# Graph layers, 2048 nodes on one core: pieces of units 3 to 6 gathered ahead and staged in memory, first layer's additions thirteen row blocks later

## The edit

GpSimd, after the gathers of the first unit, gathers the pieces for units 3 to 6 (`STAGED`, numbered 2 to 5 in the code) into the buffer `row`, which nobody uses yet. SyncE stores each of these four blocks in memory, and ScalarE's queue loads them into `listed_f` when their turn comes. In the loop GpSimd gathers only the listed rows and the feature rows for these units. VectorE waits for all four stores before its first evacuation into `row`. SyncE's own loads for the second row block come behind the stores in its order. `LAG` goes from 2 to 13: TensorE adds the first later layer's pairs thirteen row blocks later, so all but three row blocks are added after the last products.

```diff
--- before.py
+++ after.py
@@ -80,7 +80,7 @@
         self.base, self.n = self.start + turns * self.per, 0
 
 
-def graph_layers(nc, xT, x, adj, adjT, tables, theta, w0T, b0, w2, b2, w3, xw_dram, r_dram, own_dram, out):
+def graph_layers(nc, xT, x, adj, adjT, tables, theta, w0T, b0, w2, b2, w3, xw_dram, r_dram, own_dram, staged_dram, out):
     N, F = x.shape
     KB = N // P
     CW = 512
@@ -93,7 +93,8 @@
     SLOT = P
     MOST_UNITS = KB // UNIT
     assert SLOT * KB >= N - P
-    LAG = 2
+    LAG = 13
+    STAGED = range(2, 6)
     GB = 4
     NG = KB // GB
     FAR = 4096.0
@@ -124,6 +125,7 @@
         lists = sb("lists", [SLOT, KB * KB + KB, 2], U32)
         list_at, list_r = lists[:, :, 0], lists[:, :, 1]
         picks = [sb(f"picks{h}", [SLOT, UNIT, 2], U32) for h in range(2)]
+        staged_picks = sb("staged_picks", [SLOT, len(STAGED), UNIT, 2], U32)
         more_units = sb("more_units", [P, 1], U32)
         gathered = sb("gathered", [P, TOP, F], F32)
         y0 = sb("y0", [P, F], F32)
@@ -187,6 +189,7 @@
         turns = [len(range(u, KB, DEPTH)) for u in range(DEPTH)]
         xT_s = g_bc[0:F, :]
         sum_out = at[:, HI, :, bass.ts(KB - 1, P)]
+        staged_f = row[:, :].rearrange("p (s b c) -> p s b c", b=UNIT, c=P)
         own_in, own_t, own_f = [listed_f[:, h, :] for h in range(2)], listed_f[:, 2, :], listed_f[:, 3, :]
         own_pair = [listed[:, 1 + h] for h in range(2)]
         tri = listed[:, 0, HI, :]
@@ -257,6 +260,9 @@
         xw_stored = sem("xw_stored")
         pool_step = sem("pool_step")
         picked = sem("picked")
+        staged_gathered = [sem(f"staged_gathered{v}") for v in STAGED]
+        staged_loaded = [sem(f"staged_loaded{b}") for b in range(UNIT)]
+        staged_stored = [sem(f"staged_stored{v}") for v in STAGED]
         ident_ready = sem("ident_ready")
         exp_done = sem("exp_done")
         t_ready = sem("t_ready")
@@ -387,6 +393,10 @@
             own_lhs = own_l[:, :, :].rearrange("p u n -> p (u n)")
             sp.dma_start(own_lhs, own_dram[0:P, :]).then_inc(own_loaded, 16)
             sp.dma_start(own, r_dram[0:P, :]).then_inc(own_loaded, 16)
+            for s in range(len(STAGED)):
+                sp.wait_ge(staged_gathered[s], 16 * UNIT)
+                sp.dma_start(staged_dram[s * P:s * P + P, :], row[:, s * UNIT * P:(s + 1) * UNIT * P]) \
+                    .then_inc(staged_stored[s], 16)
             with sp.Fori(1, KB) as i:
                 sp.wait_ge(own_used, i)
                 sp.dma_start(own_lhs, own_dram[bass.ds(i * P, P), :]).then_inc(own_loaded, 16)
@@ -471,7 +481,10 @@
             def gather_unit(v, h):
 
                 first = isinstance(v, int) and v == 0
-                wait_apart(pool, picked, v + 1)
+                if isinstance(v, int):
+                    pool.wait_ge(picked, [1, 2 + len(STAGED)][v])
+                else:
+                    wait_apart(pool, picked, v + 1)
                 for b in range(UNIT):
                     if not first:
                         wait_apart(pool, listed_ready, v * UNIT + (b + 1 - UNIT))
@@ -490,6 +503,35 @@
                         bounds_check=N - 1, oob_is_err=False,
                     ).then_inc(r_loaded[b], 16)
 
+            def slots_of(v):
+
+                i = v // units
+                return i * KB + (v % units) * UNIT
+
+            def stage(v):
+
+                s = STAGED.index(v)
+                nc.gpsimd.tensor_copy(staged_picks[:, s], lists[:, bass.ds(slots_of(v), UNIT), :]).then_inc(picked, 1)
+                pool.wait_ge(picked, s + 2)
+                for b in range(UNIT):
+                    pool.indirect_dma_start(
+                        out=staged_f[0:SLOT, s, b, :], out_offset=None, in_=adjT,
+                        in_offset=bass.IndirectOffsetOnAxis(ap=staged_picks[:, s, b, 0:1], axis=0),
+                    ).then_inc(staged_gathered[s], 16)
+
+            def gather_rows(v):
+
+                for b in range(UNIT):
+                    if b < UNIT - 1:
+                        pool.wait_ge(slot_used[b], v)
+                    else:
+                        pool.wait_ge(tile_ready, v * CH)
+                    pool.indirect_dma_start(
+                        out=slots[0:SLOT, b].rearrange("p u n -> p (u n)"), out_offset=None, in_=r_dram,
+                        in_offset=bass.IndirectOffsetOnAxis(ap=staged_picks[:, STAGED.index(v), b, 1:2], axis=0),
+                        bounds_check=N - 1, oob_is_err=False,
+                    ).then_inc(r_loaded[b], 16)
+
             def gather_best(v, last=False):
 
                 if last:
@@ -513,11 +555,17 @@
             pool.wait_ge(tp_ready[3], KB)
             pick(0, 0)
             gather_unit(0, 0)
+            for v in STAGED:
+                stage(v)
             pick(1, 1)
             gather_unit(1, 1)
             pool.wait_ge(lists_ready, 2)
-            pick(2, 0)
-            with pool.Fori(1, units * (KB // 2)) as pair:
+            for v in STAGED:
+                gather_rows(v)
+                if v == STAGED[-1]:
+                    pick(v + 1, 0)
+                gather_best(v - 2)
+            with pool.Fori(STAGED[-1] // 2 + 1, units * (KB // 2)) as pair:
                 for h in range(2):
                     v = pair * 2 + h
                     gather_unit(v, h)
@@ -618,7 +666,11 @@
                         act.wait_ge(slot_used[b], v)
                     else:
                         act.wait_ge(tile_ready, v * CH)
-                act.wait_ge(listed_loaded[b], v * 16 + 16)
+                if isinstance(v, int) and v in STAGED:
+                    act.wait_ge(staged_loaded[b], STAGED.index(v) * 16 + 16)
+                else:
+                    before = 0 if isinstance(v, int) else len(STAGED)
+                    act.wait_ge(listed_loaded[b], v * 16 + (16 - before * 16))
                 nc.scalar.activation(listed[0:SLOT, b, HI, :], listed_f[0:SLOT, b, :], ACT.Copy,
                                      scale=t1_scaled[:, 0:1]) \
                     .then_inc(listed_hi, 1)
@@ -626,6 +678,8 @@
             def unit(v, after_first=True):
                 for b in range(UNIT):
                     split_listed(v + 1, b)
+                if isinstance(v, int) and v + 2 in STAGED:
+                    load_staged(v + 2)
                 if after_first:
                     deviation0(v - 1)
 
@@ -644,8 +698,18 @@
             act.wait_ge(gbank_ready, CH)
             for q in range(CH):
                 nc.scalar.mul(g_bc[:, bass.ts(q, CW)], G_BANKS[q][:, :], 1.0 / V_SCALE).then_inc(g_ready, 1)
-            unit(0, after_first=False)
-            with act.Fori(1, more * KB + (KB - 1)) as v:
+            def load_staged(v):
+
+                s = STAGED.index(v)
+                act.wait_ge(staged_stored[s], 16)
+                act.wait_ge(listed_ready, v * UNIT)
+                for b in range(UNIT):
+                    act.dma_start(listed_f[:, b, :], staged_dram[s * P:s * P + P, b * P:b * P + P]) \
+                        .then_inc(staged_loaded[b], 16)
+
+            for v in range(STAGED[-1]):
+                unit(v, after_first=v > 0)
+            with act.Fori(STAGED[-1], more * KB + (KB - 1)) as v:
                 unit(v)
 
             deviation0(more * KB + (KB - 2))
@@ -977,6 +1041,8 @@
                 hand_over(v)
 
             dve.wait_ge(g_ready, CH)
+            for s in range(len(STAGED)):
+                dve.wait_ge(staged_stored[s], 16)
             unit(0, after_first=False)
             with dve.Fori(1, more * KB + (KB - 1)) as v:
                 step.enter(v - 1, 10)
@@ -1383,8 +1449,9 @@
             for name, a in arrays.items()]
     xw = nc.dram_tensor("xw", (n, f), F32, kind="Internal").ap()
     r_pairs = nc.dram_tensor("r_pairs", (n, 2 * n), F16, kind="Internal").ap()
+    staged_pieces = nc.dram_tensor("staged_pieces", (4 * P, 4 * P), F32, kind="Internal").ap()
     own_pairs = nc.dram_tensor("own_pairs", (n, 2 * P), F16, kind="Internal").ap()
     out = nc.dram_tensor("out", (n, f), F32, kind="ExternalOutput").ap()
-    graph_layers(nc, *args, xw, r_pairs, own_pairs, out)
+    graph_layers(nc, *args, xw, r_pairs, own_pairs, staged_pieces, out)
     r = run_bass_kernel_spmd(nc, [arrays], core_ids=[0])
     return r.results[0]["out"]
```

## The program it belongs to

```python
def _L0_gnn_ref(x, A, theta, W, b, k):          # k = 4
    S = _laplacian(A)
    S = _poly(S, theta)                         # I + t0 S + t1 S @ S
    S = _laplacian(S)
    rank = jnp.argsort(jnp.argsort(-S, axis=-1), axis=-1)
    S = S * jnp.where(rank < k, 1.0, 0.0)       # the four largest of each row
    return (S @ x) @ W.T + b
...
x = _layernorm(x + _L0_gnn_ref(x, adj, theta, W, b, 4))
x = _layernorm(x + _L1_gnn_ref(t, x, adj))      # 1 - 0.1 x - 0.01 sum(x * (adj @ x))
x = _layernorm(x + _L2_gnn_ref(x, adj, W, b))   # concat(x, mean of neighbours) @ W, relu, unit norm
x = _layernorm(x + _L3_gnn_ref(x, adj, weight)) # (adj @ x) @ weight
```

## The kernel as it stood

| | |
|---|---|
| median of three runs | 528.27 us (527.14 to 532.58) |
| profiled execution | 526.2 us |
| its span in the trace | 524.4 us |
| PE busy / DVE / ACT / POOL in the span | 77% / 70% / 30% / 52% |
| loop of row blocks | about 176 to 420 us |
| mean granted TensorE clock | 0.832 of full |
| DMA share of the page's loop slices | mostly 0.8 to 0.9 |

### Profiler output for the unedited kernel

The page is one execution under the profiler, slowest core; times in us unless marked ns, Lnnn a source line. Parts: engine busy times, 40 slices in busy tenths (PEclk is TensorE's granted clock), DMA queues, the critical chain, the costliest instruction groups (busy, mean ns, idle before and its releaser), DMA issues.

```text
span 524.4 us, 14129 instructions
## 1 busy us (share of the span) xinstructions
PE 405.1 (77%) x5494; PEld 276.0 (53%) x5494; DVE 366.3 (70%) x849; ACT 156.5 (30%) x288; POOL 273.7 (52%) x336
## 2 busy tenths in 40 slices
PE   0863576668686999899989998999898924894991
PEld 0763566658586443445444444444444423893991
DVE  1664898989976355777677677677766876558746
ACT  4585879687326210111111111101111000111113
POOL 0554657657653257777777776777777250000000
PEclk9965655555555899999999999999999977897896
DMA  7979988884554399898978897889898100000001
GB/s 274 270 261 294 317 274 276 250 294 196 191 196 169 119 350 357 304 350 304 324 279 327 327 361 281 296 316 350 305 364 325 63 18 5 7 4 1 4 4 40
DMA packets 34486, 118.60 MB, mean 226 GB/s; under 512 B 13008, under 2 KB 19280, under 8 KB 21456
## 3 DMA queue, kind: packets, MB, share of 16 engines
q1 hardware_dynamic: 21120, 56.04, 32.1%
q0 software_dynamic: 13312, 61.75, 31.5%
HBM read 110.56 MB, written 18.87 MB: 247 GB/s over the span
## 4 chain that ended last, share of the span: by engine, by line
DVE 23%; DMA 20%; PE 19%; issue 16%; POOL 10%; ACT 8%; SPq 2%; DVEq 1%; POOLq 1%; ACTq 0%
DMA listed_f<-adjT,picks 7%; DMA gathered<-xw,gather_idx 5%; PE bank L1125 4%; POOL gathered L501 4%; PE bank L1126 4%; PE bank L1127 4%; DVE slots L725 4%; POOL slots L487 4%; DMA slots<-adj 3%; ACT slots L558 3%; DMA row<-adj 3%; DVE next_best L932 2%; DVE x_mem L801 2%; DMA r_pairs<-slots 2%; PE bank L1323 1%
## 5 line engine op out<-in xcount | busy, mean ns | idle before, releaser
L1182 PE MATMUL bank<-ident,slots 128*128 128x128 f16 x512 | 58.1, 305 | 53.0 <-ACT slots L558 46.6
L1125 PE MATMUL bank<-slots,listed 128*128 128x512 f16 x256 | 97.0, 379 | 0.0
L1126 PE MATMUL bank<-slots,listed 128*128 128x512 f16 x256 | 97.0, 379 | 0.0
L1127 PE MATMUL bank<-slots,listed 128*128 128x512 f16 x256 | 97.0, 379 | 0.0
L487 POOL DMA_INDIRECT slots<-r_pairs,picks x64 | 65.2, 1018 | 39.1 <-issue 18.8
L1182 PEld LDWEIGHTS bank<-ident,slots 128*128 128x128 f16 x512 | 50.3, 142 | 57.3 <-ACT slots L558 35.9
L478 POOL DMA_INDIRECT listed_f<-adjT,picks x64 | 62.4, 975 | 23.4 <-issue 16.1
L501 POOL DMA_INDIRECT gathered<-xw,gather_idx x60 | 57.4, 956 | 24.9 <-issue 14.9
L622 ACT ACTIVATE listed<-listed_f,t_scaled 128x128 f16<-128x128 f32 x64 | 24.8, 399 | 99.8 <-DMA listed_f<-adjT,picks 97.8
L1125 PE MATMUL bank<-slots,at 128*128 128x64 f16 x512 | 49.5, 197 | 2.6 <-DVE slots L1041 2.6
L877 DVE SCALAR_TENSOR_TENSOR listed<-listed_f,t_scaled,listed 128x128 f16<-128x128 f32 x64 | 21.5, 351 | 40.6 <-ACT listed L622 37.7
(11 more groups left out here) (197 smaller groups left out, 976.5 us busy)
## 6 DMA issues: line engine op xcount, KB each, us to landing
r_pairs<-slots SPq DMA_DIRECT2D x16, 1024.0 KB, 9.2
slots<-r_pairs SPq DMA_DIRECT2D x16, 1024.0 KB
slots<-adj SPq DMA_DIRECT2D x10, 1024.0 KB, 7.3
row<-adj SPq DMA_DIRECT2D x6, 1024.0 KB, 6.7
listed_f<-adjT SPq DMA_DIRECT2D x16, 64.0 KB, 9.1
own_pairs<-listed SPq DMA_DIRECT2D x16, 64.0 KB, 8.9
own_l<-own_pairs SPq DMA_DIRECT2D x16, 64.0 KB
listed_f<-adjT,picks POOLq DMA_INDIRECT x64
```

The costliest lines, as they stand in the source:

```text
L1125: nc.tensor.matmul(acc, lhs_hi, rhs_hi, start=start, stop=False, skip_group_check=skip)
L1126: nc.tensor.matmul(acc, lhs_hi, rhs_lo, start=False, stop=False, skip_group_check=skip)
L1127: return nc.tensor.matmul(acc, lhs_lo, rhs_hi, start=False, stop=stop, skip_group_check=skip)
L1182: ins = nc.tensor.transpose(banks[t][:, :].bitcast(F16)[:, bass.ts(k, P)], nat[u][:, part, bass.ts(h * KB // 2 + k, P)], ident16[:, :])
```

## On the chip

Run time went up by 2.2%.

The changed kernel took 541.79 us in the median (538.61 to 544.27), the kernel before 529.95 us beside it. The ratio is 1.0221, with a 95% interval of 1.013 to 1.0312. The forecast was 527.5 us, in a range from 520.5 to 535.0: no change. The profiled execution took 538.61 us, its span is 536.9 us, against 524.4 before.

The account below looks back on a forecast made before the run. No engine full, GpSimd closest at 15.7 us a row block; for staged units a loop of waits limits, 14.8 us. Terms +5.5 - 3.5 - 1 - 2 = -1 us against 528.3 gave 527.5 us, range 520.5 to 535.0.

Parts of the forecast that it names:

- Putting the additions off: Loop over row blocks: the first layer's additions hide behind VectorE's evacuation, so taking them out gives perhaps 1 us.
- The start: Ahead of the first evacuation: 16 moved gathers overfill GpSimd's 14.7 us idle, unit 2's come 6 to 8 us later; charge 5.5 us.
- The strongest way to slower: Row buffer free only when all four staged stores land: full 8 us stay, wait loop gives nothing back, 535 us; slower 0.22.
- The staged units: Units 3 to 6 in the loop: a chain of waits limits at 14.8 us per row block, winning 3.5 us in all.
- The end: Behind the products: twelve additions fit the gap and keep the clock up; last addition and first projection save 2 us.
- the sum -1 us: Whole kernel: +5.5 start, -3.5 staged units, -1 additions out of the loop, -2 end; no change, within 1% 0.54.

## Looking back

### Why the prediction was wrong

The change made the kernel about 12 us slower, 541.8 us against 530.0, where 527.5 us and no change were forecast. Two causes of about equal size add up. The staging alone cost 6.7 us (535.3 against 528.6, ratio 1.0145, 1.0085 to 1.0204), because the loop starts late. Putting the additions thirteen row blocks off alone cost 4.9 us (533.5 against 528.6, ratio 1.0111, 1.0054 to 1.0168), because TensorE then idles longer in the loop and its clock falls. The full change measured once more was slower still (544.6 against 528.8, ratio 1.0297, 1.0249 to 1.0344); how much more than the sum of the two parts it costs is not settled.

**Putting the additions off: the step that failed.** The prediction held that the first layer's additions, 1.5 us of matmuls in each row block, hide in the loop behind VectorE's evacuation, so that taking them out would give perhaps 1 us. The first half was right: TensorE does wait there. The conclusion was wrong, because an engine's work in a wait is not worthless when its clock hangs on it. Before, TensorE idled 15.6 us in the loop, in two short waits per row block, 3.4 us ahead of the block's own products and 12.2 us ahead of the additions. In the change it idled 31.0 us, and with the additions put off alone 27.4 us, in one wait per row block of up to 6.3 us. The granted clock, 1.00 through the loop before, fell to 0.79 and 0.89 in seven of the loop's 15 windows of 16 us. One of the seven, behind the 7.00 us gap at the start, belongs to the staging: the kernel with the staging alone has it too. After a gap of 4.81 us the next products started 0.43 us apart (1.2 GHz) for 5.5 us, and only then 0.22 us apart (2.4 GHz). Later work waits for these slow products: GpSimd's gathers, and behind them VectorE's next evacuation but one. On the pages each of the three lines that hold the products has 6% of the chain that ended last, where it had 4% before. The loop took 238.5 us instead of 232.2 us. The Trainium skill, in "TensorE: Matmul & The Clock Gate", section "What's actually happening", says that the low clock is the default and that activity releases it; by that rule, idling in the loop brings the low clock back, and the traces agree (0.79 in the 16 us that hold the 4.81 us gap).

Filling the gaps shows that it is the missing work and not the additions' place. With eleven blocks of 48 discarded matmuls in the gaps, and the additions still thirteen row blocks off, the kernel without staging took 528.8 us against 528.8 (ratio 1.0011, 0.9984 to 1.0037), although TensorE did about 15 us more; without the filling the ratio was 1.0111. In the full change the same filling brought the ratio from 1.0221 to 1.0109, and the loop from 238.5 to 232.7 us. Nothing waits for these matmuls, so only TensorE's activity is left as what they change. That the clock carries it rests on this and on the slow products in the chain. The one profiled execution of the filled kernel without staging was its longest, with the clock at 0.92 to 0.97 in seven of 15 windows; how the clock stood in the loop of its usual ones was not seen. The size of the clock's part is less sure than its sign. The profiled execution with the additions put off alone was its shortest, and most of its loop's extra 3.4 us came from one gather that landed 2.5 us late before the clock first fell.

**The start: right in kind, a little small, and not given back.** The prediction said that 16 staged gathers do not fit in GpSimd's 14.7 us of idle time, that the second unit comes 6 to 8 us late, and charged 5.5 us. The gather that the first evacuation waits for was issued 4.6 us late and took 2.0 us longer to land, so the evacuation came 6.6 us late, 193.35 against 186.77, and the loop with the staging alone gave back only 1.4 us of it. With only two units staged it came at 185.84 us and the kernel took 528.3 us against 528.6, so the loss belongs to the number of units staged. It is shared by SyncE's load of the second row block's own rows, which stands behind the four stores: with the staging alone it was this load that ended TensorE's 6.88 us of idling. The prediction left this load out. The two were not taken apart. The strongest way to slower that the prediction named, 535 us because the row buffer comes free only when all four stores have landed, is what the staging alone took, but by luck: VectorE's wait for the stores was over at 187.10 us, 6.25 us ahead of the evacuation. Nor did that way name the clock, and the change took 541.8 us.

**The staged units.** The prediction expected 3.5 us back from four staged units, since not GpSimd but the chain of feature gathers, VectorE and TensorE would then limit. With the staging alone two staged row blocks took 30.7 and 30.6 us (evacuations at 207.95, 238.65 and 269.23 us), where 29.6 us were forecast and 31.9 and 32.1 us passed before. So the direction was right and the gain smaller, about 2.8 us for the four, of which the whole loop kept 1.4 us. These are single traces, and with two units staged the pair took 32.8 us. In the full change the same chain holds products at the low clock and a feature gather that took 6.30 us to land: the evacuations at 208.87 and 242.56 us are 33.7 us apart.

**The end.** The prediction expected 2 us from a TensorE that keeps its clock behind the loop. The twelve additions did fit there, and the last ran at 1.00 instead of 0.60, but from the last evacuation to the end of the span passed 105.0 us instead of 105.4. The additions ahead of the gap did not keep the clock up for what comes after it: TensorE made two matmuls from 452 to 456 us, and the projection ran at 0.52, as before at 0.50.

So the sum -1 us was made of +5.5, -3.5, -1 and -2. In the traces it reads +6.6 for the start, +6.3 for the loop and -0.4 for the end. The loop, expected 4.5 us shorter, is the term that has the wrong sign, and within it the 1 us that the additions' removal was to give: alone it cost 4.9 us.

### What to carry to other kernels

Before small matmuls are moved out of a loop because they only fill a wait, look at the granted clock of the loop and at the gap that they leave: where it is 1.00 and they split the gaps, their removal can cost more than their time (here 4.9 us instead of 1 us won). Work moved into an engine's idle time has to fit in it with its true per-instruction cost, wait and copy included (16 gathers took 21.7 us, 14.7 us were idle), and every order behind it, such as another queue's loads, moves too. The engine that stands as the busiest in a loop can have a chain of waits just behind it, and removing its work wins only up to that chain: taking 5.0 us of gathers from each of four row blocks shortened them by some 0.7 us each in the one trace.

### What was not expected of the hardware

TensorE at the low clock stays there well into the work: in the stretch that begins at 228.53 us, thirteen products of 512 columns, 5.5 us, started 0.43 us apart before the pace doubled. The Trainium skill gives, in "TensorE: Matmul & The Clock Gate", section "Wait — 56ns, not 53.3ns?", 426.7 ns between starts at the low and 215.7 ns at the high clock for 512 columns; the trace agrees, with 0.43 us (228.93 to 229.36) and 0.22 us (234.37 to 234.59).

The low clock need not come in the gap itself. In the kernel with the additions put off and the gaps filled, after 2.32 us of idling the products restart at 221.69 us; the first seven start 0.22 us apart, up to 223.00 us, and from 223.38 us on they start 0.43 us apart.

The filling did not keep the clock equally well in both kernels: the clock was 1.00 in 13 of 15 windows in the one profiled execution of the full change with its gaps filled, and in eight of 15 in the one of the kernel with the additions put off alone and its gaps filled. Whether that is the kernel or the execution was not tried.
